# A two-layer graph attention kernel: x transposed by DMA as fp16 parts, and the next batch's projections spread over slots 1 to 20

## The edit

x of batch 0 goes as before. The rows of every later batch are first split into fp16 parts as they lie, and then transposed by DMA:

- ScalarE writes the high part of a block from x_t to `x_parts` (`high_part_x`), VectorE the low part (`low_part_x`). `x_parts` has two buffers (XS), so a part waits until the block two earlier has been turned.
- SP turns both parts of a block with one transposing DMA from `x_parts` to xT (`turn_x`), 128 x 512 fp16, 128 KB. xT has four buffers (XQ). A turn waits for the parts and for the projection that last read its buffer.
- `project1` waits for that DMA's own semaphore (`xT_turned`).
- The loads of x into x_t wait for the parts (`x_parted`) where they waited for TensorE's transposes.

The slots are new tables. For i from 1 on the projections stand in slots 1, 3, 6, 9, 12, 14, 17, 20 (`L_PROJ1_SPREAD`); body 0 keeps the old ones, without transposes. In bodies 1 to 6 blocks 4 to 7 of the next batch are parted in VectorE's slots 8, 10, 13, 16; in bodies 0 to 5 blocks 0 to 3 of the batch after it in slots 33, 35, 37, 39. In body 0 all eight blocks of batch 1 are parted in slots 1 to 15. ScalarE's high part stands one slot before, SP's turn one slot after.

The second half of a projection goes to xtr_ps, and misc_ps is left alone by it. So the waits for `grow1_ready` and `grow2_ready` move from the first projection to `turn_amax1`, in slot 22.

```diff
@@ tables and buffers
+XS = 2
+XQ = 4
...
+    L_PROJ1_SPREAD = (1, 3, 6, 9, 12, 14, 17, 20)
+    L_PARTS_FIRST = (1, 5, 7, 9, 10, 12, 13, 15)
+    L_PARTS_AHEAD = (33, 35, 37, 39)
+    L_PARTS = (8, 10, 13, 16)
...
-        xT = sb("xT", [P, 2, KC, P])
+        xT = sb("xT", [P, XQ, KC, P])
+        x_parts = sb("x_parts", [P, XS, 2, D], F16)
...
             def proj1_slot(i, n):
-                return (n + 2, n) if first(i, 0) else (L_PROJ1[n], L_PROJ1[n] - 2)
+                if first(i, 0):
+                    return n + 2
+                return L_PROJ1_SPREAD[n] if split and i >= 1 else L_PROJ1[n]
+
+            def parts_at(i, L):
+                ...
+                if i == 0 and L in L_PARTS_FIRST:
+                    parts.append((1, L_PARTS_FIRST.index(L)))
+                if 1 <= i < B - 1 and L in L_PARTS:
+                    parts.append((i + 1, XR + L_PARTS.index(L)))
+                if 0 <= i < B - 2 and L in L_PARTS_AHEAD:
+                    parts.append((i + 2, L_PARTS_AHEAD.index(L)))
...
-                return acc[2 * (n % 2):2 * (n % 2) + 2] if first(i, 0) else (proj_ps, misc_ps)
+                if first(i, 0):
+                    return acc[2 * (n % 2):2 * (n % 2) + 2]
+                return (proj_ps, xtr_ps) if split else (proj_ps, misc_ps)
@@ SP
+                def turn_x(b, n):
+                    hold(sp, x_parted, (b - 1) * T + n + 1)
+                    hold(sp, proj1_done, T if first(b, 2) and n < XQ else b * T + n - XQ + 1)
+                    sp.dma_start_transpose(xTs[:, n % XQ, :, :, :].rearrange("p k c n -> p (k c) n"),
+                                           x_parts[:, n % XS, :, :].rearrange("p k d -> p (k d)")).then_inc(turned(b, n)[0], 16)
...
+                        for b, n in parts_at(i, L - 1):
+                            turn_x(b, n)
@@ TensorE, project1
-                    pe.wait_ge(xT_ready, b * T + n + 1)
+                    if by_dma(b):
+                        pe.wait_ge(*turned(b, n))
+                    else:
+                        pe.wait_ge(xT_ready, b * T + n + 1)
...
-                        pe.wait_ge(grow1_ready, i + 1)
-                        if has(i)[1]:
-                            pe.wait_ge(grow2_ready, i)
+                        if not split:
+                            pe.wait_ge(grow1_ready, i + 1)
+                            pe.wait_ge(grow2_ready, i) if has(i)[1] else None
@@ ScalarE
+                def high_part_x(b, n):
+                    j = (b - 1) * T + n
+                    act.wait_ge(x_loaded[n % XR], 16 * (2 * b + n // XR + 1))
+                    if j >= XS:
+                        act.wait_ge(x_norms_ready, b * T + n - XS + 1)
+                        act.wait_ge(*turned(*divmod(b * T + n - XS, T)))
+                    nc.scalar.mul(x_parts[:, n % XS, 0, :], x_t[:, n % XR, :], XSCALE).then_inc(xT_high, 1)
...
+                        for b, n in parts_at(i, L + 1):
+                            high_part_x(b, n)
@@ VectorE
+                def low_part_x(b, n):
+                    dve.wait_ge(xT_high, b * T + n + 1)
+                    nc.vector.scalar_tensor_tensor(out=x_parts[:, n % XS, 1, :], in0=x_t[:, n % XR, :], scalar=XSCALE,
+                                                   in1=x_parts[:, n % XS, 0, :], op0=ALU.mult, op1=ALU.subtract).then_inc(x_parted, 1)
...
+                        for b, n in parts_at(i, L):
+                            low_part_x(b, n)
```

More of the change, by code:

```diff
@@ L220, in one_pass @@
             xT_ready = sem("xT_ready")
+            x_parted = sem("x_parted")
+            xT_turned = [sem(f"xT_turned{k}") for k in range(XQ)]
             proj1_done = sem("proj1_done")
@@ L310, in first, with by_dma, turn_slot, turned @@
                 return isinstance(i, int) and i < n
+            def by_dma(b):
+                return split and not first(b, 1)
             def proj1_slot(i, n):
-                return (n + 2, n) if first(i, 0) else (L_PROJ1[n], L_PROJ1[n] - 2)
+                if first(i, 0):
+                    return n + 2
+                return L_PROJ1_SPREAD[n] if split and i >= 1 else L_PROJ1[n]
+            def turn_slot(i, n):
+                return None if by_dma(i + 1) else proj1_slot(i, n) - 2
+            def parts_at(i, L):
+                if not split:
+                    return []
+                parts = []
+                if i == 0 and L in L_PARTS_FIRST:
[4 more added lines that the diff above has]
+                    parts.append((i + 2, L_PARTS_AHEAD.index(L)))
+                return parts
+            def turned(b, n):
+                j = (b - 1) * T + n
+                return xT_turned[j % XQ], 16 * (j // XQ + 1)
             def ends(i):
@@ L412, in load_x @@
                 def load_x(b, n, i):
-                    if not first(b, 1) or n >= XR:
+                    if by_dma(b) and not (first(b, 2) and n < XR):
+                        hold(sp, x_parted, (b - 1) * T + n - XR + 1)
+                    elif not first(b, 1) or n >= XR:
                         hold(sp, xtr_done, b * T + n - XR + 1)
                     sp.dma_start(x_t[:, n % XR, :], x[b, n * P:(n + 1) * P, :]).then_inc(x_loaded[n % XR], 16)
+                def turn_x(b, n):
[3 more added lines that the diff above has]
+                                           x_parts[:, n % XS, :, :].rearrange("p k d -> p (k d)")).then_inc(turned(b, n)[0], 16)
                 def load_adj(b, s, i):
@@ L445, in store_y, with later_x_slot @@
                     sp.dma_start(out[b, d * P:(d + 1) * P, :], y_tile(b, d)).then_inc(out_stored[d % XR], 16)
+                def later_x_slot(i, n):
+                    if not by_dma(i + 1):
+                        return turn_slot(i, n - XR) + 1
+                    return L_PARTS_FIRST[n - XR] + 1 if i == 0 else n - XR
                 def body(i, par):
@@ L610, in project2 @@
                         pe.wait_ge(v2_raw, i * T + n - 1)
-                    elif has(i)[2] and n == 1:
+                    elif has(i)[2] and n == 1 and not split:
                         pe.wait_ge(xT_ready, (i + 2) * T)
@@ L623, in turn_amax1 @@
                     pe.wait_ge(amax_ready, i + 2)
+                    if split and has(i)[0]:
+                        pe.wait_ge(grow1_ready, i + 1)
+                    if split and has(i)[1]:
+                        pe.wait_ge(grow2_ready, i)
                     nc.tensor.transpose(turned_ps[0:H, :], amax[:], ident[:]).then_inc(amax_turned, 1)
@@ L922, in body @@
                         for n in range(T):
-                            if nxt and L == proj1_slot(i, n)[1] + 1:
+                            if nxt and not by_dma(i + 1) and L == turn_slot(i, n) + 1:
                                 high_part_xT(i + 1, n, i)
+                        for b, n in parts_at(i, L + 1):
+                            high_part_x(b, n)
                         for n in range(T):
-                            if nxt and L == proj1_slot(i, n)[0] + 1:
+                            if nxt and L == proj1_slot(i, n) + 1:
                                 copy_raw1(i + 1, n, i)
@@ L963, in body @@
                         for n in range(T):
-                            if split and nxt and L == proj1_slot(i, n)[1] + 2:
+                            if split and nxt and not by_dma(i + 1) and L == turn_slot(i, n) + 2:
                                 take_x_norms(i + 1, n)
+                        for b, n in parts_at(i, L):
+                            take_x_norms(b, n)
                         for n in range(T):
@@ L1331, in body @@
                         for n in range(T):
-                            if split and nxt and L == proj1_slot(i, n)[1] + 1 and not (first(i, 0) and n == 0):
+                            if split and nxt and not by_dma(i + 1) and L == turn_slot(i, n) + 1 and not (first(i, 0) and n == 0):
                                 low_part_xT(i + 1, n, i)
+                        for b, n in parts_at(i, L):
+                            low_part_x(b, n)
                         if l1 and u < H and L - 1 in elu_slot:
```

18 lines of the change are left out of this document (11 added, 7 removed).

## What the kernel has to compute

```python
def gat_layer(x, mask, W, a_src, a_dst, bias, concat):
    xl = (x @ W).reshape(B, N, H, F)
    asrc = jnp.einsum('bnhf,hf->bnh', xl, a_src)
    adst = jnp.einsum('bnhf,hf->bnh', xl, a_dst)
    e = jax.nn.leaky_relu(asrc[:, :, None, :] + adst[:, None, :, :], 0.2)
    e = jnp.where(mask[..., None], e, NEG_INF)
    attn = jax.nn.softmax(e, axis=1)
    out = jnp.einsum('bsdh,bshf->bdhf', attn, xl)
    ...
mask = (adj > 0) | jnp.eye(N, dtype=bool)[None]
h = jax.nn.elu(gat_layer(x, mask, W1, att_src1, att_dst1, b1, concat=True))
h = gat_layer(h, mask, W2, att_src2, att_dst2, b2, concat=False)
out = layernorm(x + h)
```

## Baseline

| | us |
|---|---|
| median of three runs | 859.67 |
| profiled execution, whole | 859.83 |
| its span, first to last instruction | 857.7 |
| TensorE busy (matmuls) | 800.9 |
| VectorE busy | 714.6 |
| ScalarE busy | 545.0 |
| GpSimd busy | 167.6 |

### One profiled run, no edit

How to read it: one execution, slowest core, us unless ns; L and a number is a source line. 1 busy time by engine, 2 the same in 40 slices (tenths; PEclk the granted TensorE clock), 3 DMA queues, 4 the chain that set the end, 5 groups by cost and what they waited for, 6 DMA issues and landing times.

```text
span 857.7 us, 24588 instructions
## 1 busy us (share of the span) xinstructions
PE 800.9 (93%) x9449; PEld 735.0 (86%) x9449; DVE 714.6 (83%) x1587; ACT 545.0 (64%) x1666; POOL 167.6 (20%) x235
## 2 busy tenths in 40 slices
PE   7779978999999999999999999999999999999895
PEld 5669968998899988998889988999889998999784
DVE  4797789798897988879887988979888898997385
ACT  3746774876657765776758766677657767554331
POOL 0000000011610136001630116101450006311131
PEclk9779999999999999999999999999999999999998
DMA  8214210234132432334222341324324142240011
GB/s 271 92 50 143 80 78 35 81 121 162 56 102 63 145 127 65 98 130 138 69 79 73 118 166 52 109 68 148 113 77 139 54 139 67 82 125 2 14 38 54
DMA packets 45006, 81.93 MB, mean 96 GB/s; under 512 B 5520, under 2 KB 31824, under 8 KB 44880
## 3 DMA queue, kind: packets, MB, share of 16 engines
q1 hardware_dynamic: 44880, 80.27, 28.3%
HBM read 71.70 MB, written 8.55 MB: 94 GB/s over the span
## 4 chain that ended last, share of the span: by engine, by line
PE 63%; DVE 22%; issue 6%; ACT 5%; POOL 3%; DMA 1%; SPq 0%; POOLq 0%; DVEq 0%; ACTq 0%
PE acc L652 12%; PE acc L654 12%; PE acc L653 12%; PE pair_ps L618 11%; DVE p L1074 6%; DVE p L1065 5%; PE pair_ps L594 4%; PE misc_ps L594 4%; PE htr_ps L602 3%; DVE hT L1087 2%; PE pair_ps L568 2%; POOL rstd L993 1%; PE acc L594 1%; DVE v L1278 1%; POOL rstd L991 1%
## 5 line engine op out<-in xcount | busy, mean ns | idle before, releaser
L652 PE MATMUL acc<-v,p 128*128 128x129 f16 (+1 forms) x2528 | 499.5, 232 | 8.9 <-DVE v L1268 3.3
L654 PE MATMUL acc<-v,p 128*128 128x129 f16 (+1 forms) x2528 | 499.1, 231 | 0.0
L653 PE MATMUL acc<-v,p 128*128 128x129 f16 (+1 forms) x2528 | 498.9, 231 | 0.0
L1065 DVE SCALAR_TENSOR_TENSOR p<-G,ug,mask 128x1024 f32<-128x1024 f32 x248 | 315.3, 1272 | 2.0 <-DMA G<-g_rows 2.0
L652 PEld LDWEIGHTS acc<-v,p 128*128 128x128 f16 x2528 | 250.7, 99 | 18.8 <-DVE v L1268 5.3
L653 PEld LDWEIGHTS acc<-v,p 128*128 128x128 f16 x2528 | 249.5, 99 | 14.1
L654 PEld LDWEIGHTS acc<-v,p 128*128 128x128 f16 x2528 | 248.0, 98 | 6.6
L618 PE MATMUL pair_ps<-w,hT 128*128 128x258 f32 x512 | 122.7, 386 | 9.2 <-DVE hT L1087 7.6
L773 ACT ACTIVATE z<-acc,rden 128x128 f32<-128x128 f32 x256 | 90.7, 369 | 64.0 <-DVE rden L1079 61.8
L1000 POOL TENSOR_TENSOR y<-y,bias 128x256 f32<-128x256 f32 x48 | 50.2, 1051 | 411.6 <-DMA y<-in_x_dram 408.2
L618 PEld LDWEIGHTS pair_ps<-w,hT 128*128 128x128 f32 x512 | 94.1, 192 | 23.9 <-DVE hT L1087 9.7
(11 more groups left out here) (169 smaller groups left out, 1065.3 us busy)
## 6 DMA issues: line engine op xcount, KB each, us to landing
adj<-in_adj_dram SPq DMA_DIRECT2D x64, 512.0 KB, 4.8
G<-g_rows SPq DMA_DIRECT2D x38, 512.0 KB, 3.8
x_t<-in_x_dram SPq DMA_DIRECT2D x64, 128.0 KB, 2.2
y<-in_x_dram SPq DMA_DIRECT2D x48, 128.0 KB, 4.1
out_dram<-y SPq DMA_DIRECT2D x48, 128.0 KB, 1.7
raw<-in_x_dram SPq DMA_DIRECT2D x16, 128.0 KB, 3.3
out_dram<-raw SPq DMA_DIRECT2D x16, 128.0 KB, 2.9
hT<-in_L_gnn_W_dram SPq DMA_DIRECT2D x2, 256.0 KB
```

The lines of the kernel that those rows point to most:

```text
L652: nc.tensor.matmul(dst, p_hi, v_lo, start=(s == 0), stop=False)
L653: nc.tensor.matmul(dst, p_hi, v_hi, start=False, stop=False)
L654: return nc.tensor.matmul(dst, p_lo, v_hi, start=False, stop=(s == T - 1))
L1065: nc.vector.scalar_tensor_tensor(out=p[:, (par + u) % 2, s, :], in0=pair_ps[:] if in_psum else G1[:, u % 2, :], scalar=ug1[:, par, 0, s * ...
```

## Forecast, written ahead of the run

TensorE bounds the kernel, with VectorE at nearly the same pace. 2.8 us a body, 16.8 in six, plus 1.0 in body 0 take 17.8 off 859.83: 842 us, forecast range 836 to 849 (0.57), wide range 833 to 858.

## Measured

The kernel now needs 1.6% less time.

The changed kernel takes 846.0 us (median of 4 runs, 845.4 to 846.3) against 859.7 for the kernel before on the same chip: 0.984 of its time, 95% interval 0.9823 to 0.9857. The profiled execution took 846.24 us with a span of 844.1, so 13.6 us less than before.

A forecast was written before the change was run, and what follows sets the result against it.

The forecast's parts named there:

- Middle bodies: Bodies 1 to 6, all costed as one middle body: 2.8 us less each, 96.9 us long, 16.8 in six.
- VectorE's 2.85: VectorE starts slot 21's weights at 376.9 against 379.75, 2.85 us earlier, less than TensorE's 3.4.
- Projections from slot 1 on: TensorE, slots 0 to 20: early projections and no transposes let slot 21 begin 3.4 us earlier, with 0.3 waits in slots 7, 15.
- the filled wait of slot 3: TensorE's 1.13 us standstill for z in slot 3 is filled by the second projection.
- Body 0: Old projection slots: 1.76 us of transposes saved, 0.8 given back for ScalarE's wait for the block two earlier, 1.0 kept.
- among the second layer's long products: Four low parts of x moved to VectorE's slots 33 to 39, taking 4 x 0.42 off slots 8 to 20.
- Landings: DMA transposes of 128 KB on SP's queue: 4 us taken each, nothing exposed; 7.8 would cost some 1.5 a body.
- at nothing: SP's queue: loads of x and G2's share stand behind each turn, but are wanted later, so no cost.
- Rival 2: ScalarE's projection copies ahead of z cost 0.55 in five slots, swallowing 2.1 of 2.8 a body: 855; chance 0.14.
- Rival 1: VectorE and ScalarE keep up entirely, slots 7 and 15 wait for nothing: 4.0 us a body, 834; chance 0.09.
- Rival 3: Transposes land late for projections 4 to 7: gain gone from 8.6 us landing, 947 at 11.6; chance 0.15.

The follow-up runs named there:

- e1: Changed kernel with the projections of bodies 1 to 6 back in slots 9, 11, 12, 14, 15, 17, 18, 20: 844.4 us, 0.9843 of the kernel before.
- e5: Changed kernel with the low parts of v2 from VectorE's slot 10 on instead of 16: 839.3 us, 0.9776 of the kernel before.
- e6: Changed kernel with old projection slots and all eight parts of the next batch in slots 1, 3, ... 15 of the body before: 865.6 us, 1.0082.
- e2: Changed kernel with body 1 like body 0: old projection slots, all eight parts within each, new order from body 2 on: 849.0 us, 0.9879.
- e10: Changed kernel with old projection slots (9 to 20) and low parts of v2 from slot 10 on: 839.8 us, 0.9764 of the kernel before.
- e9: Changed kernel with projections in slots 1, 3, 5, 9, 12, 13, 17, 20 and low parts of v2 from slot 10: 835.5 us, 0.9734.
- e11: e9 with body 0's parts of x in slots 1, 3, ... 15 instead of 1, 5, 7, 9, 10, 12, 13, 15: 835.1 us, 0.9707.
- e3: Changed kernel with projections in slots 1, 3, 5, 9, 12, 13, 17, 20, so none right before slots 7 and 15: 840.5 us, 0.979.
- e7: Changed kernel with each transposing DMA done twice, the second issued once the first has landed: 870.9 us, 1.0138 of the kernel before.
- e8: Changed kernel with each transposing DMA done three times, one after the other: 982.3 us, 1.1439 of the kernel before.

## Afterwards

### Why the prediction was right, and where a term was off

**The time.** 846.0 lies 4 us above the forecast's 842 and inside both its own range and the wide one. The kernel became faster, as the likeliest case had it, by 13.7 us of the 17.8.

**Middle bodies: right in the sum.** 96.9 us were forecast and 97.0 measured, with 0.31 left of slot 3's wait and 0.27 each in slots 7 and 15 against 0.3 and 0.3. TensorE's x transposes fell from 128 to 16. VectorE followed TensorE only in part, as forecast: TensorE reached slot 21 2.9 us earlier (forecast 3.4), VectorE 2.5.

**VectorE's 2.85: near in sum, not in its parts.** Slot 21's weights came 43.2 us after the body's start where 42.8 was forecast, 2.5 us won and not 2.85. The forecast had a slip that helped it: 377.0 less three plain slots, two with a projection and 0.4 is 366.6 and not 366.8, and 10.0 more is 376.6, so its own terms give 3.2. From slot 21 to slot 31 another 0.3 was won, which was not forecast, so the whole of 2.7 is in part luck. Two things work against each other there. In bodies 1 to 5 of the kernel before, one elu stood beside GpSimd's bias add of the residuals and took 1.22 us for 0.68; its rows on VectorE and on GpSimd in body 3 were

```profile
387.44 1.22 DVE L1087 SCALAR_TENSOR_TENSOR hT<-e,z 128x512 f32<-128x512 f32 x1
```

```profile
385.10 3.01 POOL L1000 TENSOR_TENSOR y<-y,bias 128x256 f32<-128x256 f32 x2 [45.08 <-DMA y<-in_x_dram]
```

After the change the adds come earlier and miss the elu (0.68 in body 3), but they meet a low part of v2 and a weights tile instead:

```profile
375.57 1.00 DVE L1362 SCALAR_TENSOR_TENSOR v<-raw,E,v 128x256 f16<-128x256 f32 x1
...
376.77 1.48 DVE L1143 SCALAR_TENSOR_TENSOR p<-G,ug,mask 128x1024 f32<-128x1024 f32 x1
```

```profile
375.56 1.60 POOL L1078 TENSOR_TENSOR y<-y,bias 128x256 f32<-128x256 f32 x2 [40.20 <-DMA y<-in_x_dram]
```

Their usual lengths are 0.48 and 1.27, so 0.7 us is lost where 0.5 was: the collision moved and did not go. The 0.3 comes from slot 21, whose weights and the next slot's start 1.83 us apart for 2.29: in the kernel before VectorE stood idle there, 0.23 of it for ScalarE's copy of the last projection. These are readings of the rows; no run moved the adds alone.

**Projections from slot 1 on: the step's size was forecast, its worth against the old slots was not.** The prediction built the gain from the transposes and the filled wait of slot 3 as if both brought their own. By e1 the transposes with the parts ahead bring all of it, since the waits of slots 7, 15, 27 and 31 cost what those of slots 3 and 19 did. Slots 7 and 15 were in the sum, slots 27 and 31 were thought of only as VectorE's.

**Body 0: 0.1 for 1.0.** Slots 10 to 19 gave 2.1 us. Slots 7 and 9 took 1.8 of them (2.84 and 5.33 for 1.90 and 4.43), and the time after the start of slot 31 grew by 0.4 (21.89 for 21.45). The prediction gave back 0.8 for ScalarE's wait for the block two earlier. ScalarE did wait 4.8 us, once, but TensorE did not stand still for it.

Slot 7 is VectorE's. VectorE works without a gap until slot 8 begins, before and after the change, and two low parts of x now stand in that stretch; each moves what follows by 0.34 us. Slot 8 begins 23.9 us after the body's start for 23.2.

Slot 9 is the clock's. In these stretches of the changed kernel and then of e1, whose body 0 has the same instructions (busy us of each engine, then PEclk, DMA share, GB/s), TensorE's granted clock is at its lower level of 1.2 GHz, and not 2.4, for 5 x (0.45 + 0.23) / 0.5 = 6.8 us and for 3.4:

```profile
60.00:65.00 5.00, 3.44 (x30) 3.31 (x31) 5.00 (x10) 1.45 (x6) 0.00 (x0) 0.55 0.57 134
65.00:70.00 5.00, 5.00 (x58) 4.33 (x57) 3.30 (x10) 3.57 (x13) 0.00 (x0) 0.77 0.50 113
```

```profile
60.00:65.00 5.00, 3.02 (x30) 2.95 (x30) 5.00 (x11) 1.89 (x8) 0.00 (x0) 0.66 0.45 142
65.00:70.00 5.00, 5.00 (x72) 4.75 (x70) 4.57 (x13) 3.60 (x14) 0.00 (x0) 1.00 0.59 119
```

Slot 9 takes 5.33 us in the first and 3.93 in the second; the kernel before has 0.66 and 1.00, as e1. In e5 and e6 the clock is low for 3.4 us too and slot 9 takes 3.9, but slot 12 then is 1.2 and 1.6 longer, as TensorE waits for ScalarE's copy. So the clock sets slot 9 and not always the body. Why it stays low longer in some of the kernels is open.

The last slots are VectorE's again, and belong to what follows.

**Body 1: 1.3 for 2.8.** It was costed as a middle body, and is not one in two places. In the kernel before its slot 3 takes 1.48 us and waits for nothing, so the projection in slot 3 fills no wait; in body 3 that was worth 2.82 + 1.33 - 3.27 = 0.9. The other 0.6 is lost in slots 0 to 2, which take 10.71 us for 8.80 with 1.33 us of projection in them. They wait for v (L1338), which VectorE makes without a gap from 123 to 135 us, and three of the low parts that were put into slots 33 to 39 of body 0 stand in this chain:

```profile
124.26 0.42 DVE L1275 SCALAR_TENSOR_TENSOR x_parts<-x_t,x_parts 128x256 f16<-128x256 f32 x1
...
129.09 0.42 DVE L1275 SCALAR_TENSOR_TENSOR x_parts<-x_t,x_parts 128x256 f16<-128x256 f32 x1
...
133.91 0.42 DVE L1275 SCALAR_TENSOR_TENSOR x_parts<-x_t,x_parts 128x256 f16<-128x256 f32 x1
```

At 0.34 each they are the 0.4 at the end of body 0 and the 0.6 here. e2, which makes no part in these slots, has neither: slots 0 to 3 of its body 1 take 10.28 us, as in the kernel before. Here the step "among the second layer's long products" failed: body 0 has no second layer's aggregation, and VectorE paces its last slots.

The granted clock does not explain the difference. It falls for 5 x (1 - 0.66) / 0.5 = 3.4 us at the start of body 1, but so it does at the same place in the kernel before (0.66 in 135:140). In the changed kernel it stood at full speed until 135, with TensorE busy 2.24 of the 5 us before:

```profile
130.00:135.00 5.00, 2.24 (x25) 1.68 (x24) 5.00 (x13) 2.80 (x12) 0.00 (x0) 1.00 0.13 26
135.00:140.00 5.00, 4.56 (x40) 4.25 (x41) 4.26 (x8) 0.00 (x0) 0.00 (x0) 0.66 0.72 186
```

Nor does the drop make the projection in slot 1 dearer: e10 has the same 0.66 and no projection there, and its slots 0 to 2 take 9.38 us, just the 1.33 less. Where the drop falls differs between runs, and that has a price. In e9 it came at 125:130 and in e11 at 135:140, and from slot 31 of body 0 to slot 4 of body 1, where both have the same instructions, they took 34.3 and 35.2 us. The pair e1 and e10, also the same there, took 31.1 with the drop before 130 and 32.7 with it after 135.

```profile
125.00:130.00 5.00, 5.00 (x17) 4.06 (x16) 5.00 (x13) 4.62 (x18) 0.00 (x0) 0.67 0.13 26
```

**Body 5 and the end: not in the sum.** In body 5 of the profiled execution slot 3 waited for a layer norm whose residual came late: SP took 1.16 us for a load's issue that takes 0.37 elsewhere, and GpSimd waited 1.48:

```profile
521.03 1.16 SPq L482 DMA_DIRECT2D y<-in_x_dram  x1
```

```profile
523.93 0.73 POOL L1078 TENSOR_TENSOR y<-y,bias 128x256 f32<-128x256 f32 x1 [1.48 <-DMA y<-in_x_dram]
```

Body 5 was between 95.3 and 99.6 in e1, e3, e5, e9 and e10. In body 6, 2.1 were won for 2.8. Between its slots 21 and 31 the bias adds met nothing before the change and two low parts of v2 after it, which took 0.4 and 0.5 us longer; that fits, and no run shows it. The 1.0 us lost from body 7 on is not explained; that part took from 123.3 (e6) to 126.7 (e11) in other kernels.

**Landings: the value was right, SP's price was missing.** 4 us were taken, 2.5 alone and 3.9 beside a load of G were measured, no projection waited. SP's queue was costed "at nothing", which held for this kernel and is the weakest sentence: a transposing DMA holds SP 1.19 us as a median, against 0.37 for the others, and once T grows it is the queue that turns a covered landing into a wait (e7, e8). The Trainium skill (VectorE: DVE Perf Modes, The three transpose paths) gives 1309 ns for one 128x128 block of bf16 on the crossbar. Four such blocks of fp16 in one transfer landed in 2.5 us here, half of the estimate of 5.2, and the measurement decides. The Trainium skill (DMA: Bandwidth & Descriptors, Queues, rings and completion order) says that each DMA engine consumes its descriptors in ring order. The trace agrees: 2.5 us alone, 3.9 with a load of G ahead.

**The rivals.** Rival 2's collisions were two in a body, as in the sum, and not five. Rival 1 (VectorE and ScalarE keep up, 834) is where e9 and e11 arrive, 835, by two further edits that take z's waits in slots 7 and 15 and VectorE's lag away. Rival 3 (late transposes) is a real mechanism: with each transpose done twice the kernel before wins. Its threshold, 8.6 us from the sum of the allowances, was too high, as e7 lost 25 us with 6.7 us from issue to landing. e6 shows that it needs no longer landing either, only the parts in the wrong body.

### What to carry to other kernels

When a table of slots is moved, list the new waits with the same care as the old: here 2.1 us of waits were exchanged for 1.95, and two numbers moved by one slot (e3) were worth 4.3 to 5.5 us. Look at the first and last bodies by themselves: a price from a middle body failed here where the second layer was not there to hide VectorE's new work. With parts made only in the body before, the DMA's transposes brought nothing here (e6); it mattered less how long one takes to land than what else stands in the queue between part and issue. A transfer's allowance is not its own: on one queue with blocking waits, the neighbour's landing is part of it (e7).
